# Two stages of a vision block: the pooling sums of a norm in PSUM with its last three tiles pooled after the next steps, and a scatter divided by ranks among three queues

## The diff under test

In the recurrence's norm the sum of the pooling goes to free columns of the PSUM banks of groups 2 and 3 and no longer to SBUF. Tiles 13 to 15 of a norm are pooled by VectorE after the steps that follow it, ahead of the next norm's first tile; the store of yp follows a window later. In the scatter, SP puts ranks 0 to 2, ACT ranks 3 to 5 and POOL ranks 6 and 7 of every expert, for all four batches, and each waits for both kinds of put of the expert before. The token list is laid out by expert, rank, batch.

```diff
         pairs = TILE // (2 * WIN)
         tiles = COLS * WIN // TILE
         ADDS = 4
-        pmax, psum_ = (s.sb(nm, [128, 2, pairs, WIN // 2]) for nm in ("pmax", "psum"))
+        pmax = s.sb("pmax", [128, 2, pairs, WIN // 2])
         yp = s.sb("yp", [128, 2, B, WIN // 2, PH])
         gcols = COLS // GROUPS
         pv_banks = [s.ps(f"pv{i}") for i in range(GROUPS)]
         pv = [bank[:, 0:gcols].rearrange("p (l j) -> p l j", j=ROWS) for bank in pv_banks]
+
+        psum_ = [bank[:, gcols:gcols + pairs * WIN // 2] for bank in pv_banks[2:4]]
+        LEFT = 3
 
         pc = [s.ps(f"pc{i}") for i in range(2)] + pv_banks[0:2]
...
             return (p * WINDOWS + 2 * q + half) * tiles
 
+        def window_before(q, half):
+
+            if half:
+                return q, 0
+            return (q - 1, 1) if not isinstance(q, int) or q else None
+
+        def steps_before_norm(p, q, half):
+
+            last = half and isinstance(q, int) and q == half_windows - 1
+            return first_step(p, q, half) + WIN + (0 if last else WIN)
...
                     load(wy, "wxs", q + 1, half, wx_in[half])
-                    store(p, q, half)
+                    if before := window_before(q, half):
+                        store_y(p, *before)
+                    store_r(p, q, half)
                     sp.wait_ge(r_out[half], 16 * (half_windows * p + q + 1))
                     load(xr, "x1s", q + 1, half, x1_in[half])
...
-                                    wait(pe, normed, tiles_before(p, q, 0))
-                                elif isinstance(q, int) and q == 0:
-                                    wait(pe, normed, tiles_before(p, 0, 0))
+                            if k == 0:
+
+                                before = window_before(q, half)
+                                n = tiles_before(p, *before) if before else tiles_before(p, 0, 0)
+                                if i < 2:
+                                    wait(pe, normed, n)
                                 else:
-                                    wait(pe, normed, tiles_before(p, q - 1, 1))
+                                    wait(pe, yp_ready, n - LEFT)
                             step(rhs, i, first_step(p, q, half) + k)
...
+            def pool_four(p, q, half, u, steps_read=None):
+
+                n = tiles_before(p, q, half)
+                squares = xn[:, u % 4].rearrange("p (s f) -> p s f", f=2 * ROWS)
+                dve.wait_ge(normed, n + u + 1)
+                wait(dve, yp_ready, n + u - 1)
+                v.tensor_reduce(pmax[:, u % 2].rearrange("p i v -> p (i v)"), squares, AX.X, ALU.max)
+                if steps_read is not None:
+                    for i in (2, 3):
+                        dve.wait_ge(y_ready[i], steps_read)
+                v.tensor_reduce(psum_[u % 2], squares, AX.X, ALU.add).then_inc(pooled, 1)
+
+            def pool_out(p, q, half, u):
+
+                dve.wait_ge(pooled, tiles_before(p, q, half) + u + 1)
+                if u == 0:
+                    wait(dve, yp_out[half], 16 * (half_windows * p + q))
+                b, row = u * pairs // PH, u * pairs % PH
+                v.scalar_tensor_tensor(yp[:, half, b, :, row:row + pairs].rearrange("p v i -> p i v"),
+                                       psum_[u % 2].rearrange("p (i v) -> p i v", v=WIN // 2), 0.25, pmax[:, u % 2],
+                                       ALU.mult, ALU.add).then_inc(yp_ready, 1)
+
+            def pool_left(p, q, half, steps_read):
+
+                for u in range(tiles - LEFT, tiles):
+                    pool_four(p, q, half, u, steps_read if u == tiles - LEFT else None)
+                    if u > tiles - LEFT:
+                        pool_out(p, q, half, u - 1)
+                pool_out(p, q, half, tiles - 1)
+
             def norm(p, q, half):
                 n = tiles_before(p, q, half)
-                for u in range(tiles + 2):
-                    if u < tiles:
-                        dve.wait_ge(rstd_ready, n + u + 1)
-                        wait(dve, r_ready, n + u - 3)
-                        wait(dve, pooled, n + u - 3)
-                        v.tensor_tensor(xn[:, u % 4], pc[u % 4][:], rstd[:, u % 2], ALU.mult).then_inc(normed, 1)
-                    if 1 <= u < tiles + 1:
-                        squares = xn[:, (u - 1) % 4].rearrange("p (s f) -> p s f", f=2 * ROWS)
-                        flat_pool = lambda buf: buf[:, (u - 1) % 2].rearrange("p i v -> p (i v)")
-                        dve.wait_ge(normed, n + u)
-                        wait(dve, yp_ready, n + u - 2)
-                        v.tensor_reduce(flat_pool(pmax), squares, AX.X, ALU.max)
-                        v.tensor_reduce(flat_pool(psum_), squares, AX.X, ALU.add).then_inc(pooled, 1)
-                    if 2 <= u:
-                        dve.wait_ge(pooled, n + u - 1)
-                        if u == 2:
-                            wait(dve, yp_out[half], 16 * (half_windows * p + q))
-                        b, row = (u - 2) * pairs // PH, (u - 2) * pairs % PH
-                        v.scalar_tensor_tensor(yp[:, half, b, :, row:row + pairs].rearrange("p v i -> p i v"),
-                                               psum_[:, (u - 2) % 2], 0.25, pmax[:, (u - 2) % 2],
-                                               ALU.mult, ALU.add).then_inc(yp_ready, 1)
+                if before := window_before(q, half):
+                    pool_left(p, *before, steps_before_norm(p, q, half))
+                for u in range(tiles):
+                    dve.wait_ge(rstd_ready, n + u + 1)
+                    wait(dve, r_ready, n + u - 3)
+                    wait(dve, pooled, n + u - 3)
+                    v.tensor_tensor(xn[:, u % 4], pc[u % 4][:], rstd[:, u % 2], ALU.mult).then_inc(normed, 1)
+                    if 1 <= u <= tiles - LEFT:
+                        first = u == 1 and not before
+                        pool_four(p, q, half, u - 1, steps_before_norm(p, q, half) if first else None)
+                    if 2 <= u <= tiles - LEFT + 1:
+                        pool_out(p, q, half, u - 2)
 
             def run(p):
                 def steps(q, half):
@@ -842,6 +881,7 @@
                         for i in range(GROUPS):
                             step(half, k, i, first_step(p, q, half) + k)
...
         xt = d["outflat"]
         MERGES = 4 + B * (3 + TOPK)
 
-        PUTTERS = 3
-        CYCLE = PUTTERS
-
-        def put_all_of(eng, turn, job):
-
-            i, b = divmod(job, B)
-            e = turn * CYCLE + i
-            by_pool = lambda j: j % PUTTERS == PUTTERS - 1
-            pools_turn = next(j for j in range(CYCLE) if by_pool(j * B + b))
-            _, tokens = nc.values_load_multi_w_load_instructions(
-                tokrow[0:1, bass.ds(e * BK + b * TOPK, TOPK)], (eng.engine,), min_val=0, max_val=TOK - 1,
-                skip_runtime_bounds_check_because="an index of a token is under their count")
-            if isinstance(e, int) and e == 0:
-                eng.wait_ge(new_ready, b + 1)
-            elif by_pool(job - B):
-                eng.wait_ge(put_by_pool[b], 16 * TOPK * (turn + int(i > pools_turn)))
-            else:
-                eng.wait_ge(put_by_hand[b], 16 * TOPK * ((CYCLE - 1) * turn + i - int(i > pools_turn)))
-            for k, t in enumerate(tokens):
-                eng.dma_start(xt[:, b, bass.ds(t, 1)], new[:, b, k, bass.ds(e, 1)], allow_slow_non_contiguous=True
-                              ).then_inc((put_by_pool if by_pool(job) else put_by_hand)[b], 16)
-
-        def put_share(eng, mine):
-
-            def cycle(turn, experts):
-                for job in range(mine, experts * B, PUTTERS):
-                    put_all_of(eng, turn, job)
-            full, left = divmod(EXPERTS, CYCLE)
+        SP_RANKS, ACT_RANKS, POOL_RANKS = range(0, 3), range(3, 6), range(6, TOPK)
+        BY_HAND = len(SP_RANKS) + len(ACT_RANKS)
+
+        def put_ranks(eng, ranks, sems):
+
+            def expert(e, first):
+                _, tokens = nc.values_load_multi_w_load_instructions(
+                    tokrow[0:1, bass.ds(e * BK + ranks.start * B, len(ranks) * B)], (eng.engine,), min_val=0,
+                    max_val=TOK - 1, skip_runtime_bounds_check_because="an index of a token is under their count")
+                for b in range(B):
+                    if first:
+                        eng.wait_ge(new_ready, b + 1)
+                    else:
+                        eng.wait_ge(put_by_hand[b], 16 * BY_HAND * e)
+                        eng.wait_ge(put_by_pool[b], 16 * len(POOL_RANKS) * e)
+                    for i, k in enumerate(ranks):
+                        eng.dma_start(xt[:, b, bass.ds(tokens[i * B + b], 1)], new[:, b, k, bass.ds(e, 1)],
+                                      allow_slow_non_contiguous=True).then_inc(sems[b], 16)
             eng.wait_ge(rows_in, 32)
-            cycle(0, CYCLE)
-            with eng.Fori(1, full) as turn:
-                cycle(turn, CYCLE)
```

(45 more changed lines are left out.)

## The program it belongs to

```python
# x is (4, 128, 256, 256); tokens t are (4, 65536, 128)
def step(yt, wx_t):
    yt = jax.nn.sigmoid(wx_t + yt @ Vt)
    return (yt, yt)
_, ys = jax.lax.scan(step, y0, jnp.swapaxes(Wx, 0, 1))
t = t + ys                                   # end of layer 0; x = t as an image
# layer 1: x + conv(ln_c(x)), where conv begins with
xr = x.reshape(B, C, H // 2, 2, W // 2, 2)   # x is ln_c of the image here
y = xr.max(axis=(3, 5)) + xr.mean(axis=(3, 5))
...
# layer 1, experts: E, K = 64, 8; flat_idx holds the chosen tokens of a batch
weighted = jnp.einsum('beo,bke->bkeo', out, topv).reshape(Bn, K * E, O)
outputs = outputs.at[jnp.arange(Bn)[:, None], flat_idx].add(weighted)
```

## The kernel as it stood

| what | before |
|---|---|
| median of three runs | 10344.2 us (10337.82 to 10352.62) |
| profiled execution | 10336.81 us, span 10335.2 us |
| busy: PE, DVE, ACT, POOL | 82%, 70%, 60%, 44% of the span |
| granted clock of PE, mean | 0.904 |
| recurrence with norm (first to last pooling) | 3950.3 to 5971.0 us |
| scatter (first to last DMA issue) | 9597.8 to 10326.4 us |

### Profiler output for the unedited kernel

One profiled execution on the slowest core, in us unless ns is written; L12 is line 12 of the kernel. 1 busy time (PEld: TensorE's weight loads), 2 busy tenths in 40 slices (PEclk: granted clock), 3 DMA queues, 4 the chain that ended last, 5 costly groups with the idle time before them and its releaser, 6 DMA issues. The chain is left out here.

```text
span 10335.2 us, 125128 instructions
## 1 busy us (share of the span) xinstructions
PE 8461.4 (82%) x29618; PEld 4920.6 (48%) x29618; DVE 7277.1 (70%) x12239; ACT 6197.9 (60%) x10583; POOL 4539.2 (44%) x3710
## 2 busy tenths in 40 slices
PE   6899999999999987777777778898899999967300
PEld 3455555555555544333333367787633333327100
DVE  2678878878788778888888864665599999971000
ACT  2689888989888877666666621121277777750000
POOL 0233333333333325555555530222277777750355
PEclk8999999999999998888888989999999999985555
DMA  3466666666666665555555411101388888874122
GB/s 123 90 108 118 118 116 111 117 119 115 112 114 122 108 136 229 211 209 209 209 210 210 184 58 67 63 5 67 104 248 244 245 247 251 244 201 116 1 2 2
DMA packets 1455904, 1436.38 MB, mean 139 GB/s; under 512 B 259553, under 2 KB 1376161, under 8 KB 1426145
## 3 DMA queue, kind: packets, MB, share of 16 engines
q1 hardware_dynamic: 1334946, 1431.63, 51.4%
q10 hardware_dynamic: 97920, 0.39, 0.8%
q0 software_dynamic: 22784, 1.44, 0.3%
HBM read 692.40 MB, written 740.32 MB: 139 GB/s over the span
## 5 line engine op out<-in xcount | busy, mean ns | idle before, releaser
L389 POOL TENSOR_TENSOR ap_x_low<-ap_x,ap_x_high 128x512 fp32r<-128x512 f32 x512 | 664.7, 1298 | 2084.6 <-DVE ap_x_high L82 2084.6
L919 POOL TENSOR_TENSOR rn_xr<-rn_xr,rn_xn 128x512 f32<-128x512 f32 x512 | 651.3, 1272 | 812.1 <-DVE rn_xn L821 812.1
L734 PE MATMUL rn_pv<-rn_wy,g_VT 128*128 128x256 f32 x2160 | 621.2, 454 | 417.2 <-ACT rn_wy L869 252.6
L1417 POOL TENSOR_TENSOR es_x<-es_rr,es_up 128x512 f32<-128x512 f32 x512 | 736.4, 1438 | 433.2 <-DVE es_up L1358 433.1
L82 DVE CAST ap_x_high<-ap_x 128x512 fp32r<-128x512 f32 x1024 | 763.0, 745 | 220.5 <-PE ap_pq L90 130.4
L90 PE MATMUL ap_pc<-ap_x_low,g_cen_high 128*128 128x512 f32 x1024 | 803.6, 785 | 79.6 <-POOL ap_x_low L401 78.1
L401 POOL TENSOR_TENSOR ap_x_low<-ap_x,ap_x_high 128x512 fp32r<-128x512 f32 x512 | 661.2, 1292 | 337.3 <-DVE ap_x_high L82 337.3
L869 ACT ACTIVATE rn_wy<-rn_pv,g_bnss 128x256 f32<-128x256 f32 x1088 | 489.0, 481 | 448.4 <-DVE rn_pv L791 447.9
L734 PEld LDWEIGHTS rn_pv<-rn_wy,g_VT 128*128 128x128 f32 x2160 | 436.0, 229 | 615.6 <-ACT rn_wy L869 309.3
L1426 POOL TENSOR_SCALAR es_v<-es_vv 128x260 f32<-128x260 f32 x512 | 580.8, 1134 | 214.4 <-DVE es_vv L1368 208.3
L1498 POOL DMA_DIRECT2D out_dram<-ea_new x680 | 368.4, 542 | 635.1 <-DVE ea_new L1696 313.9
(11 more groups left out here) (234 smaller groups left out, 22865.7 us busy)
## 6 DMA issues: line engine op xcount, KB each, us to landing
rn_wy<-s_wxs SPq DMA_DIRECT2D x34, 4096.0 KB, 15.7
ap_x<-in_x SPq DMA_DIRECT2D x64, 2048.0 KB, 9.1
s_x1s<-ap_x SPq DMA_DIRECT2D x64, 2048.0 KB, 22.0
s_wxs<-ap_wx SPq DMA_DIRECT2D x64, 2048.0 KB, 16.7
rn_xr<-s_x1s SPq DMA_DIRECT2D x32, 4096.0 KB, 13.3
s_rs<-rn_xr SPq DMA_DIRECT2D x32, 4096.0 KB, 11.1
es_rr<-s_rs SPq DMA_DIRECT2D x64, 2048.0 KB, 19.3
out_dram<-es_x SPq DMA_DIRECT2D x64, 2048.0 KB, 13.8
```

Of the source, the lines that this page charges most:

```text
L389: nc.gpsimd.tensor_tensor(by_windows(x1_low, slot), tile_of(x1, slot), by_windows(x1_high, slot), ALU.subtract).then_inc(low1_ready, 1)
L734: mm(pv[i], g["VT"][:], rhs, start=True, stop=True).then_inc(product_ready[i], 1)
L919: t(flat(xr, half)[:, c], flat(xr, half)[:, c], xn[:, u % 4], ALU.add).then_inc(r_ready, 1)
L1417: nc.gpsimd.tensor_tensor(line(x3, slot).rearrange("p (j w i) -> p j w i", w=WINDOWS, i=WIN), rr[:, half, :, slot % SUP].rearrange("p w (i ...
```

## A guess before measuring

The prediction took VectorE to pace the recurrence and issue plus landing to pace the scatter's chain of experts. It summed 300 + 25 + 125 = 450 us saved, giving 9894 us, range 9815 to 9985 us.

## Measured

The edit saved 4.8% of the run time.

| | before | after |
|---|---|---|
| median | 10341.0 us (4 runs) | 9845.9 us (4 runs, 9845.2 to 9857.3) |
| profiled span | 10335.2 us | 9844.5 us |
| first to last pooling sum reduction | 2020.7 us | 1627.5 us |
| one window, from first xn to the next first xn | 64.85 us (63.4 to 64.7 in the first three) | 51.3 to 53.0 us, mean 51.88 |
| scatter, last copy of new to last issue | 673.4 us | 574.3 us |

The ratio is 0.9524, 95% interval 0.9507 to 0.954: 495 us less, where 450 was forecast. Two stages hold it: some 393 us in the recurrence, 99 us in the scatter.

The account below looks back on a forecast made before the run.

Parts of the forecast that it names:

- The main cause: Recurrence: VectorE sets the pace, and the last poolings of a norm lie between its last xn and VectorE's first step.
- Why the sums were long: Recurrence, last poolings: two sums reading SBUF alone took 7.71 us together, beside a usual 0.49 each, during GpSimd's long additions.
- Late poolings cost nothing: Recurrence, before the next norm: three late poolings, about 4.6 us plus a sigmoid wait, fit VectorE's 5.87 us wait for rstd.
- The gap between a norm's last tile and the first step: Recurrence: the step can begin near 4625.6, taking 9.8 us off the path per window, about 300 us in all.
- the gain once more between the last two norms: Recurrence, last two norms: the 9.8 us saving counted there too, beside 30 windows, within about 300 us.
- The small gains: Recurrence: shorter last tiles and a TensorE that idles less add some 25 us.
- The scatter: Scatter: issuing shrinks from 3.87 to about 1.5 us per link, over some 63 links; 125 us saved.
- The forecast for after: Scatter, changed kernel: a link could be 8.7 us, but 9.1 us is taken.
- The one for before: Scatter, kernel before: 3.87 us of issues and 7.01 to 7.44 us of landing make 11.1 us a link.
- little slack is left: Scatter: SP and ACT each issue twelve copies per expert (6.2 us), with loads of twelve indices and eight waits.

## Afterwards

### Why the prediction held, and where its terms were off

**The main cause was named, and is shown.** The kernel before lost 11.12 us in each window between the last tile of a norm and VectorE's first step, in which VectorE pooled the last tiles while GpSimd ran additions of 4.5 us. The change moves the last three tiles' pooling behind the steps, into a wait for rstd of 5.9 us. The changed kernel takes 9845.9 us instead of 10341.0, and the gap is 1.5 to 2.1 us. On a second chip, with late pooling alone, the sums left in SBUF, the kernel gained 340 us; the whole change of the recurrence, with the scatter as before, gained 403 us. Sums in PSUM alone, pooled at their old place, gained 181 us. The two parts overlap, as both take away the same two stalled sums; PSUM adds 63 us to late pooling, mostly by a tile pace of 1.99 instead of 2.11 us.

**Why the sums were long: right.** The prediction suspected GpSimd's additions, as both operands of the sum lay in SBUF. When those additions alone were held back until the poolings were done, 278 us went with no other change (one run), and the two sums took 0.60 us together instead of 7.71. In the kernel before, each of the 510 sums that started during an addition ended 0.23 to 0.25 us after it. The Trainium skill, SBUF — State Buffer, section Who interferes with whom, says that a VectorE instruction with two SBUF inputs contends with a GpSimd instruction that reads SBUF, that the later one blocks until the first is done, and that tensor_reduce on trn2 never contends. The traces agree: of the two long sums, 3.21 and 4.66 us, each ended 0.24 us after the addition in which it had started; reductions inside one took 0.69 us, and steps with an operand in PSUM 0.49.

**Late poolings cost nothing: right.** They were expected to fit into VectorE's wait for rstd ahead of the next norm. From the last step to the next first xn it is 5.9 us before and after.

**The gap between a norm's last tile and the first step: 9.8 us less forecast, 9.3 measured, in 30 windows.** The first step was taken to start 0.5 us after TensorE does. VectorE waits 0.87 to 1.39 us for the first product: TensorE had idled 3.9 us, and its clock in the 1.5 us from 4645.5 was 0.50, that is 1.2 GHz. The forecast counted the gain once more between the last two norms. There it is nothing (13.49 us before, 14.13 after), as TensorE waits for GpSimd's additions and not for VectorE. So the gap gave 278 us and not 300.

**The small gains, from shorter last tiles and less idle time of TensorE: 25 us forecast, some 115 measured; this term was mis-sized.** The norm itself became 2.75 us shorter in a window: 1.56 by the faster pace (sums in PSUM alone gave 29.39 instead of 30.95 us), 1.3 as the last tiles carry less (late pooling alone: 29.64). The faster pace was not in the sum at all: the sum's usual 0.49 us in the trace was read as its cost, but it is 0.37 when GpSimd is silent or an operand is in PSUM; it had been waiting out the end of a 1.27 us addition in nearly every tile. Another 0.95 us a window comes from the steps. In all the recurrence gave 393 us instead of 325.

**The scatter: 125 us forecast, 99 measured.** The forecast for after, 9.1 us an expert, was met, in part by luck: it is a floor of 8.3 us and 0.8 us of waits for landings, and on a third chip it was 8.4. The one for before was not: one link of the chain, 11.1 us, was taken for all 63, and their mean is 10.7. The claim that little slack is left was right: SP's own work is 8.3 us an expert. On that third chip, leaving out ACT's three of eight copies gave 8.32 us, and the changed kernel 8.36, with landing medians of 1.8 and 3.8 us. On the chip of the main measurement landings are slower (the scatter of the kernel before has a median of 4.9 us there and 4.2 on the second chip), SP waits 50 us in all for them, and the pace is 9.1. Whether copies of two queues hold each other up was not separated from other causes there.

The two errors, 68 us too little in the recurrence and 26 too much in the scatter, partly cancel; the total, 495 for 450 us, is better than its terms.

### What to carry to other kernels

When two engines run side by side, a duration in the profile may contain a wait for the other: compare an instruction's long cases, and its usual one too, with the other engine's starts and ends before taking it as a cost. A two-operand VectorE sum that must run beside GpSimd work is better with one operand in PSUM, and if that can't be, behind or ahead of the long GpSimd instruction. Moving it gave more here (340 us) than PSUM alone (181 us). And work at the end of a stage that nothing waits for soon fits into the next stage's start-up wait; measure that wait first, here 5.9 us for 4.7 us of pooling. For a chain of DMA links take the mean over the stage, not one link.

### What was not expected of the hardware

- The gap cost more than its length. In the kernel before, TensorE idled 7.9 us behind its first eight products of a window and was granted 0.80 of its clock in the steps that followed, that is partly 1.2 and partly 2.4 GHz. The last of the eight products had come down to 0.38 us; behind the idle time they took 0.63 again, VectorE's steps came 0.85 us apart at first, and 0.45 later. With GpSimd's additions held back, so that the sums were short and the idle time 0.7 us, the next product took 0.48 us and those behind it 0.38, the clock was 0.94 in the window shown, and the steps with the gap to the next norm took 20.5 us instead of 22.7. The changed kernel, which has 3.9 us of idle time ahead of a window's first product, still has 0.84 in one such stretch.
- The kernel before ran 79 us faster on a second chip; the same scatter of 4-byte writes took 621 us there against 673, 52 us less.
- With the sums in PSUM but pooled at the old place, VectorE stood still for 7.0 us in every second window without an instruction in the profile, up to the end of GpSimd's second addition. The trace shows more code loaded then (143 pieces of 8 KB over the stage, 78 in the kernel before); the cause was not resolved.
